# Attention and mixture of experts: routed results scattered to token order instead of gathered, and the result updated in place

**Profiler page.** The page is one execution under the profiler, slowest core; times in us unless marked ns, Lnnn a source line. Parts: engine busy times, 40 slices in busy tenths (PEclk is TensorE's granted clock), DMA queues, the critical chain, the costliest instruction groups (busy, mean ns, idle before and its releaser), DMA issues.

```text
span 900.7 us, 24375 instructions
## 1 busy us (share of the span) xinstructions
PE 787.6 (87%) x8205; PEld 553.7 (61%) x8205; DVE 570.2 (63%) x1195; ACT 423.2 (47%) x811; POOL 409.1 (45%) x436
## 2 busy tenths in 40 slices
PE   5689888899999874459999999999999999997882
PEld 5577767777777652236666666666666666654442
DVE  5889879898988953289833333333333333368785
ACT  4455556576666532114444444444444444445452
POOL 4023336676877765760199992000000000248783
PEclk9899999999999996759999999999999999999996
DMA  7523333354443537534111111111111111236664
GB/s 234 119 62 102 85 85 108 109 154 118 145 120 110 142 132 262 198 111 146 45 50 58 60 60 60 59 61 56 58 60 60 60 60 54 86 98 186 195 189 130
DMA packets 71382, 96.56 MB, mean 107 GB/s; under 512 B 8800, under 2 KB 58080, under 8 KB 71264
## 3 DMA queue, kind: packets, MB, share of 16 engines
q1 hardware_dynamic: 58560, 68.78, 25.6%
q0 software_dynamic: 6528, 17.83, 6.0%
q10 hardware_dynamic: 6176, 8.40, 2.9%
HBM read 63.25 MB, written 31.72 MB: 105 GB/s over the span
## 4 chain that ended last, share of the span: by engine, by line
PE 42%; POOL 6%; issue 5%; DVE 4%; DMA 2%; another core or an unknown queue 2%; ACT 1%; SPq 0%; POOLq 0%; ACTq 0%; DVEq 0%
PE bank L1230 24%; PE bank L1240 12%; POOL ya L1494 5%; PE bank L1221 4%; PE bank L1215 2%; DMA ya<-ys_scratch,pos_all 1%; POOL rsc L1500 1%; DMA xt<-xs_scratch 1%; DVE tb L1355 1%; POOL xs_scratch L561 0%; DVE tb L1351 0%; ACT lnc L1312 0%; DVE tb L1353 0%; DVE gg L1447 0%
## 5 line engine op out<-in xcount | busy, mean ns | idle before, releaser
L1230 PE MATMUL bank<-W,xh 128*128 (+1 forms) x832 | 254.0, 388 | 21.2 <-DVE xl L1436 20.2
L1494 POOL DMA_INDIRECT ya<-ys_scratch,pos_all x64 | 64.7, 1011 | 251.2 <-DMA ys_scratch<-yo 233.7
L1429 DVE TENSOR_TENSOR gl<-bank,gh 128x512 f16<-128x512 f32 x104 | 71.7, 689 | 167.5 <-ACT gh L1280 156.6
L1230 PE MATMUL bank<-W,xl 128*128 (+1 forms) x416 | 160.9, 387 | 0.0
L1240 PE MATMUL bank<-W,gh 128*128 (+1 forms) x832 | 143.4, 274 | 0.0
L1230 PEld LDWEIGHTS bank<-W,xh 128*128 128x128 f16 x832 | 81.4, 100 | 82.1 <-DVE xl L1436 24.8
L1447 DVE SCALAR_TENSOR_TENSOR gg<-sl,w_scale,bank 128x512 f32<-128x512 f32 x104 | 77.5, 746 | 70.8 <-PE bank L1230 49.6
L1240 PE MATMUL bank<-W,gl 128*128 (+1 forms) x416 | 114.0, 274 | 0.0
L561 POOL DMA_INDIRECT xs_scratch<-xn,posi x64 | 93.1, 1454 | 31.5 <-issue 19.6
L1240 PEld LDWEIGHTS bank<-W,gh 128*128 128x128 f16 x832 | 82.2, 99 | 32.3 <-issue 1.1
L1280 ACT ACTIVATE gh<-bank 128x512 f16<-128x512 f32 x104 | 62.1, 597 | 72.0 <-PE bank L1221 57.2
(11 more groups left out here) (176 smaller groups left out, 1327.4 us busy)
## 6 DMA issues: line engine op xcount, KB each, us to landing
W<-gate_scratch SPq DMA_DIRECT2D x64, 256.0 KB
xt<-xs_scratch SPq DMA_DIRECT2D x104, 128.0 KB
ys_scratch<-yo SPq DMA_DIRECT2D x72, 128.0 KB, 1.7
W<-in_L_ffn_ew_dram ACTq DMA_DIRECT2D x15, 512.0 KB, 4.1
W<-in_L_ffn_ew_dram SPq DMA_DIRECT2D x9, 512.0 KB, 8.6
x_in<-in_L_attn_x_dram SPq DMA_DIRECT2D x16, 256.0 KB, 4.1
x_scratch<-x SPq DMA_DIRECT2D x16, 256.0 KB
xs_scratch<-xn SPq DMA_DIRECT2D x16, 256.0 KB, 3.0
```

What stands on the lines that cost most here:

```text
L1230: last = mm(dst[t.side][:, :], a[t.side][:, k, :], W16[:, e, m, s, k * H:(k + 1) * H], start=(n == 0), stop=(n == 3 * KC - 1))
L1429: V.tensor_tensor(gl[u.side][:, :, :].rearrange("p c t -> p (c t)"), pGT[:, :], gh[u.side][:, :, :].rearrange("p c t -> p (c t)"), ALU.sub ...
L1494: pool.indirect_dma_start(ya[c.side][b][k][:, :], None, ys_d[:, :], bass.IndirectOffsetOnAxis(ap=pos_all[:, c.index, n:n + 1], axis=0)).th ...
```

**Starting point.**

- median of three runs: 898.05 us
- profiled execution: its own time, its span: 902.67 us, 900.7 us
- mean granted clock of TensorE: 0.952
- busy: TensorE, VectorE, ScalarE, GpSimd: 787.6, 570.2, 423.2, 409.1 us
- gathers of the combining steps, 64 on GpSimd: 64.7 us, mean 1011 ns
- residual add on VectorE, 16, line 1422: mean 692 ns
- weight splits on GpSimd from 430 to 600 us, lines 1463 to 1469: 98.6 us

**Reference program.**

```python
x = x + layernorm(linear_attention(layernorm(x)))     # x: 2 x 2048 x 256, float32
h = layernorm(x)
top_v, top_i = top_k(h @ gate_w, 2)                   # 8 experts, 2 for each token
w = softmax over the two chosen, 0 elsewhere
out = sum_e swiglu(h, ew1[e], ew2[e], ew3[e]) * w[..., e]
out = out + swiglu(h, sw1, sw2, sw3)                  # shared expert, hidden size 512
x = x + layernorm(out)
```

**Patch.** Order of the results, and where the attention output is kept.

The row that phase A scatters grows by four floats. One holds the place of the token in a list of pairs (token, choice), one the expert of the second choice. ScalarE reads both back from each routed tile; GpSimd forms the target row from them, and scatters the tile's result into a tensor that is in token order. Results wait in a ring of 28 slots that shares its memory with the shared tiles and the mix buffers. The mix then loads one plain block for each step. Phase A stores x1 in the result itself, and the normalised mix is added to it by a DMA that GpSimd issues. VectorE no longer looks up the rows of all choices.

```diff
+    DX = D + 4
+    RING, LANES = 28, 4
-        ys_d = nc.dram_tensor("ys_scratch", [RT * P, D], F32).ap()
-        x1_d = nc.dram_tensor("x1_scratch", [TOK, D], F32).ap()
+        yt_d = nc.dram_tensor("yt_scratch", [TOPK * (TOK + LANES * P), D], F32).ap()
...
-                sp.dma_start(x1_by_step[s], x1[s % 2][:, :, :]).then_inc(x1_stored[s % 2], 16)
+                sp.dma_start(out_by_step[s], x1[s % 2][:, :, :]).then_inc(x1_stored[s % 2], 16)
...
             def scatter(s):      # phase A, GpSimd
                 need(pool, S["pos_ready"], s // BATCH + 1)
                 need(pool, S["xn2_ready"], B * (s + 1))
+                pool.tensor_copy(xn2[s % XB][:, :, D:D + 2], tag_all[:, s]).then_inc(S["tag_ready"], 1)
+                need(pool, S["tag_ready"], s + 1)
...
             # phase B, ScalarE, after xh of tile t + 1
+                    if is_routed(u):
+                        e = expert_of(act, u)
+                        act.activation(tag[:, u.index - EARLY, 0:1], xt[u.side][:, D:D + 1], ACT.Copy)\
+                           .then_inc(T["tag_ready"], 1)
+                        act.activation(tag[:, u.index - EARLY, 1:2], xt[u.side][:, D + 1:D + 2], ACT.Identity,
+                                       bias=away9[:, e]).then_inc(T["tag_ready"], 1)
...
-                        due_dma(act, yo_stored, u + -(EARLY + 2))
-                        dst = yo[u.side][:, :]
+                        need_rows(act, u.index - EARLY - RING)
+                        dst = ysh[:, EARLY + (u.index - EARLY) % RING, :]
...
-                    due(act, U["oc_ready"], 1, c + -2, 1)
+                    due_dma(act, out_stored, c + -2)
...
             # phase B, SyncE
-                c, ended = step_at(t + -1), step_at(t + -3)
...
+                c = step_at(t + 2)
                 if c:
+                    if c.index == 0:
+                        for j in range(RT - LANES, RT):
+                            need_rows(sp, j)
+                    due(sp, U["mix2"], B, c + -2, B)
+                    sp.dma_start(ya[c.side].rearrange("p b k d -> p b (k d)"), yt_by_step[c.index])\
+                      .then_inc(ya_loaded[c.side], 16)
...
-            def rows_of_choices():
...
-            def residual(c):
...
-                V.tensor_tensor(x_, lnc[c.side][:, :, :], x_, ALU.add).then_inc(U["oc_ready"], 1)
...
             # GpSimd, after the weight splits
-            def gather(c):
-
-                due_dma(pool, ya_loaded, c + -2, B * TOPK)
-                due(pool, U["mix2"], B, c + -2, B)
+            def scatter(t):
+                j = t.index - EARLY
+                need(pool, T["tag_ready"], 2 * (j + 1))
+                need(pool, T["dest_ready"], j)
+                pool.tensor_scalar(second[:, :], tag[:, j, 1:2], 0.0, None, ALU.is_equal)\
+                    .then_inc(T["second_ready"], 1)
+                need(pool, T["second_ready"], j + 1)
+                pool.tensor_scalar(dest[:, j:j + 1], tag[:, j, 0:1], spare[:, j % LANES:j % LANES + 1], second[:, :],
+                                   ALU.min, ALU.add).then_inc(T["dest_ready"], 1)
+                need(pool, T["dest_ready"], j + 1)
+                due(pool, T["yo_ready"], 1, t, 1)
+                need_rows(pool, j - LANES)
                 settle(pool)
-                for b in range(B):
-                    for k in range(TOPK):
-                        n = b * TOPK + k
-                        pool.indirect_dma_start(ya[c.side][b][k][:, :], None, ys_d[:, :], bass.IndirectOffsetOnAxis(
-                            ap=pos_all[:, c.index, n:n + 1], axis=0)).then_inc(ya_loaded[c.side], 16)
+                pool.indirect_dma_start(yt_d[:, :], bass.IndirectOffsetOnAxis(ap=dest[:, j:j + 1], axis=0),
+                                        ysh[:, EARLY + j % RING, :], None).then_inc(yt_stored[j % LANES], 16)
...
+            def finish(c):
+                due(pool, U["lnc_ready"], B, c, B)
+                pool.dma_start(out_by_step[c.index], lnc[c.side][:, :, :], accum_op=ALU.add)\
+                    .then_inc(out_stored[c.side], 16)
+
+            for n in range(2):
+                pool.wait_ge(x1_stored[n], 16 * C // 2)
+            for t in range(EARLY, T0):
+                scatter(Step.of(t))
             for c in range(C):
                 rstd(Step.of(c))
-                if c + 2 < C:
-                    gather(Step.of(c + 2))
+                if c > 0:
+                    finish(Step.of(c - 1))
+            finish(Step.of(C - 1))
```

More of the change, by code:

```diff
@@ L99, in sb @@
             return ctx.enter_context(nc.sbuf_tensor(name, shape, dt))
-        xs_d = nc.dram_tensor("xs_scratch", [ROWS, D], F32).ap()
-        ys_d = nc.dram_tensor("ys_scratch", [RT * P, D], F32).ap()
-        x1_d = nc.dram_tensor("x1_scratch", [TOK, D], F32).ap()
+        xs_d = nc.dram_tensor("xs_scratch", [ROWS, DX], F32).ap()
+        yt_d = nc.dram_tensor("yt_scratch", [TOPK * (TOK + LANES * P), D], F32).ap()
+        out_by_step = out.rearrange("b (c p) d -> c p b d", p=P)
         bank = [ctx.enter_context(nc.psum_tensor(f"bank{n}", [P, 512], F32)) for n in range(8)]
@@ L118, in sandwich_kernel @@
         tab = sb("tab", [1, 2, RT], I32)
-        choice_all = sb("choice_all", [P, C, B * TOPK])
-        place_all = sb("place_all", [P, C, B * TOPK])
         iota8 = sb("iota8", [P, E])
+        away9 = sb("away9", [P, NE])
         capoff = sb("capoff", [P, E])
@@ L125, in sandwich_kernel @@
         pad_row = sb("pad_row", [P, E], U32)
-        zrow = sb("zrow", [P, D])
+        zrow = sb("zrow", [P, DX])
+        spare = sb("spare", [P, LANES])
         tile_f = sb("tile_f", [1, RT])
@@ L202, in sandwich_kernel @@
         x1 = [sa(f"x1_{n}", [P, B, D]) for n in range(2)]
-        xn2 = [sa(f"xn2_{n}", [P, B, D]) for n in range(XB)]
+        xn2_all = sa("xn2_all", [P, XB, B, DX])
+        xn2 = [xn2_all[:, n] for n in range(XB)]
         xn2T = sa("xn2T", [P, KC, B * P])
@@ L212, in sandwich_kernel @@
         slot = sa("slot", [P, E, NB])
+        choice_all = sa("choice_all", [P, C, B * TOPK])
+        place_all = sa("place_all", [P, C, B * TOPK])
+        tag_all = sa("tag_all", [P, C, B, 2])
         posi = sa("posi", [P, C, B * TOPK], U32)
@@ L228, in sandwich_kernel @@
                  " rstdo_ready ln_ready x1_ready x1_stats rstd2_ready xn2_ready xn2T_done xn2T_ready gate_done"
-                 " lg_ready top_ready chosen_ready prefix_done slot_ready pos_ready").split()
+                 " lg_ready top_ready chosen_ready prefix_done slot_ready pos_ready tag_ready").split()
         S = {n: sem(n) for n in names}
-        CONSTANTS = 16
+        CONSTANTS = 21
         VINIT = 12
@@ L348, in store_x1 @@
                 need(sp, S["x1_ready"], s + 1)
-                sp.dma_start(x1_by_step[s], x1[s % 2][:, :, :]).then_inc(x1_stored[s % 2], 16)
+                sp.dma_start(out_by_step[s], x1[s % 2][:, :, :]).then_inc(x1_stored[s % 2], 16)
             def store_xn2(s):
                 need(sp, S["xn2_ready"], B * (s + 1))
-                sp.dma_start(xs_by_step[s], xn2[s % XB][:, :, :]).then_inc(xs_stored[s % XB], 16)
+                sp.dma_start(xs_by_step[s], xn2[s % XB][:, :, 0:D]).then_inc(xs_stored[s % XB], 16)
             load_x(0)
@@ L452, in norm_x1 @@
                 need(act, S["xn2T_done"], s - XB + 1)
-                normalise(xn2[s % XB], [x1[s % 2][:, b, :] for b in range(B)], rs2[s % 2], sh2[s % 2], "xn2_ready")
+                normalise(xn2[s % XB][:, :, 0:D], [x1[s % 2][:, b, :] for b in range(B)], rs2[s % 2], sh2[s % 2], "xn2_ready")
             def turn_y(s):
@@ L521, in pool_a @@
                                     base=DH - 1, pattern=[[DH, GH]], channel_multiplier=-1))
+            link(pool.iota(away9[:, :], pattern=[[-1, NE]], base=1, channel_multiplier=0,
+                           allow_small_or_imprecise_dtypes=True))
             link(pool.iota(iota8[:, :], pattern=[[1, E]], base=0, channel_multiplier=0,
@@ L530, in pool_a @@
             link(pool.memset(zrow[:, :], 0.0))
+            link(pool.memset(zrow[:, D:D + 1], float(2 ** 20)))
+            link(pool.iota(spare[:, :], pattern=[[TOPK * P, LANES]], base=TOPK * TOK, channel_multiplier=TOPK,
+                           allow_small_or_imprecise_dtypes=True))
+            link(pool.iota(tag_all[:, :, :, 0], pattern=[[TOPK * P, C], [TOPK * SEQ, B]], base=0, channel_multiplier=TOPK,
+                           allow_small_or_imprecise_dtypes=True))
+            link(pool.memset(xn2_all[:, :, :, D + 2:DX], 0.0))
             assert made[0] == CONSTANTS
@@ L954, in choose @@
                               mi[:, steps, :, 0:TOPK].rearrange("p c b k -> p (c b) k")).then_inc(rt, 1)
-                need(dve, rt, 6 * q + 1)
+                need(dve, rt, 7 * q + 1)
+                V.tensor_copy(tag_all[:, steps, :, 1], choice_all[:, steps, :].rearrange("p c (b k) -> p c b k", k=TOPK)[:, :, :, 1])\
+                 .then_inc(rt, 1)
                 need(dve, S["pos_ready"], q)
```

(101 more changed lines are left out.)

14 lines of the change are left out of this document (4 added, 10 removed).

**Estimate beforehand.** From about 800 us GpSimd was taken to bound the kernel at 6.1 us a combining step; 898 less 12 for the gathers plus 1 of small costs gave 887, leaned to 886 us, range 873 to 902.

**After the run.** Faster: a run takes 4.0% less time than it did.

The changed kernel took 861.8 us (median of 10 runs, 856.81 to 872.71) against 898.24 us (median of 10, 893.13 to 902.21): ratio 0.9595, 95% interval 0.9558 to 0.9632. That is 36 us less, three times what was forecast.

What follows compares the result with a forecast made beforehand.

Steps and rivals of the forecast that it cites:

- GpSimd's gathers set the pace: Combining steps from about 800 us on: four gathers and one rstd cost GpSimd 6.1 us a step; TensorE's own pace 4.5.
- The size of that term: Combining stretch without gathers: 5.1 to 5.2 us a step with VectorE's waits; 13 x 0.95, about 12 us saved.
- The sum: Whole kernel: 898 - 12 + 1 = 887 us, leaning to 886 as the mix loads in one piece.
- What was hidden, as forecast: Routed tiles: scatters of two or three us fit GpSimd's idle time; silu's 0.9 us slack a tile keeps TensorE full.
- The way to the other side: Adding store over 5 us starves TensorE, 6.5 us a step; tag reads add 7 us: 910 us; slower given 0.13.
- the other small costs: Tagging of xn2, five more constants and an adding store that ends later: 1 us or so altogether.

**Why the prediction was wrong.**

The main cause of the measured 36 us is two gains of about equal size, of which 12 us of one were forecast and nothing of the other. In the profiled executions the changed kernel is 39.5 us shorter behind attention: 19.3 us in the combining stretch and 20.9 us in the first twelve tiles.

**What bounds the end.** The prediction held that GpSimd's gathers set the pace in the combining stretch, 6.1 us a step. That was right: with plain loads, issued by SyncE, in place of the gathers, the pace fell to 5.5 us and the stretch from 109.1 to 99.2 us.

**The size of that term.** The prediction put the new pace at 5.1 to 5.2 us, VectorE's 4.4 us of work and an allowance of 0.7 to 0.8 us for waits, for a gain of 13 times 0.95, about 12 us. This is one step that failed. The 13 tiles that had gone at 6.1 us took 4.8 us each in the changed kernel, 17.0 us less in all. VectorE's work was as forecast, 4.4 us a tile (27.36 of 30 us busy), but its waits were 0.4 us. A gap of 7.7 us beside the first gathers, which became 4.6 when they went, gave another 2.3 us. So the stretch gave 19.3 us. The kernel with plain loads shows 9.9 of them as the price of the gathers on GpSimd. The other 9.4 came with the rest of the change there: no residual add on VectorE, no reload of x1, one load for the mix and not four, the store turned into an adding one. Which of these counted isn't shown. With plain loads VectorE was busy 27.78 of 30 us and TensorE waited 9.8 us for its rows behind the added loads; in the changed kernel TensorE itself is busy 29.09 of 30 us.

**What was not looked at.** The sum had no term for the change of phases, from attention to the experts, where the kernel before spent 84.7 us on its first twelve tiles; the last seven of them take 4.7 us each, with or without the change. That is the larger miss, and a step that failed too: the tagging, a tiny copy on GpSimd before each four scatters of token rows, stood in the sum as a cost of part of 1 us. The change shortened these tiles to 63.8 us, and the tagging had a large part in it. While GpSimd issues indirect DMAs in a long row, one every 1.26 us, the engines that wait for TensorE go on late, up to 10.8 us after the recorded end of the matmul; the copy breaks up the row. With such a copy alone added to the kernel before, the twelve tiles took 70.8 us; with scattered rows of 1040 bytes and not 1024, and no copy, 83.1; with VectorE's lookups of all choices, which the change removes, put back into the changed kernel 64.3. So of the 20.9 us, 12 to 14 are shown to come with the copy, by one profile (70.8 us, against 83.0 to 84.7 in three kernels without it); the times of that kernel (888.94 us against 901.15) point the same way but aren't clear of noise. This includes the blocking of VectorE's operations on the row tables by GpSimd's first weight split, since the tables come before the split once the engines are held less; with only the split made to wait for the tables the twelve tiles took 77.1 us, 7.6 less. The last 7 us, from 70.8 to 63.8, were not settled. In part they may be one of those lookups: beside the split it took 4.79 us in the kernel with the copy.

The Trainium skill, in "SBUF — State Buffer", section "SBUF: two separate sides", says that VectorE and GpSimd share one pair of ports, which the operation that starts first holds to its end while the other stands still, if VectorE's is in a two-port mode, or has two inputs in SBUF while GpSimd's reads SBUF. By that rule a table operation of 72 elements that meets a split ends only when the split's operation does. The trace agrees: 3.06, 2.65 and 6.00 us in the kernel before, and 0.22, 0.22 and 0.18 us when the split was made to wait. Other operations of VectorE are not held: a reduction took 3.34 us beside the split, as without it, and the 23 gg that ran beside splits in the kernel before took 746 to 749 ns, with 725 to 749 elsewhere.

**What was hidden, as forecast.** The scatters kept up with the tiles. The reads of the tags on ScalarE moved its silu (VectorE's product after it, gg, waits for ScalarE 32.0 us in 39 tiles, where it had waited for TensorE), and TensorE stayed full, 250.00 of 250 us.

**The way to the other side.** The prediction's way to a slower kernel was an adding store that takes over 5 us to land and starves TensorE. It did not come about: the stores took 4.2 to 5.8 us, 4.7 in the median, and ScalarE waited 2.9 us in all for them, in 32 operations. The end behind the last tile grew by 2.4 us, where 1 us was allowed for this and the other small costs together. GpSimd at the end of the changed kernel:

```profile
844.90 0.70 POOL L1507 TENSOR_TENSOR rsc<-vec,half_neg 128x2 f32<-128x2 f32 x1 [1.90 <-DVE vec L1423]
845.56 1.22 POOL L1512 DMA_DIRECT2D out_dram<-lnc  x1
847.55 1.21 POOL L1512 DMA_DIRECT2D out_dram<-lnc  x1 [0.77 <-ACT lnc L1334]
```

The last store is issued at 847.55, and its issue ends at 848.76; the span ends at 856.4, 7.6 us later.

**What to carry to other kernels.**

When an engine that sets the pace is relieved, work out how full each of the others is, the queue of loads too, before adding an allowance for waits. Add up the tiles of a stretch at their undisturbed pace before asking what a change does: twelve tiles of 4.7 us that take 85 us say that 28 us lie there for whatever touches the timing. And look at what a new, harmless instruction stands between.

**What the runs showed of the hardware that was not expected.**

A long row of indirect DMAs from GpSimd, one every 1.26 us, goes along with engines that wait for TensorE being released up to 10.8 us after the recorded end of the matmul. Gaps of 7.1 to 17.8 us from one tile's gg to the next one's stood at the change of phases in all eight profiles. One of 7.7 us was also there at the first gathers of the combining stretch, at about 790 us, in the kernel before; without the gathers it was 4.6. A pause of 0.7 us after every fourth scatter shortened the hold-up, and moving eight scatters moved a part of it. A gap of 7.1 us stayed where no row was longer than four, so the length of the row isn't all of it. Busy DMA engines alone don't bring it: in the changed kernel TensorE was busy 10.00 of 10 us at a DMA share of 0.96 (360 to 370 us). Nor does it need them: in the kernel before TensorE was busy 5.74 of 15 us at a share of 0.32 (370 to 385 us). The queues that bring instructions moved one packet of 0.01 MB from 355 to 385 us there, which gives no sign of a wait for code. What in the chip connects the two was not found. Whether TensorE itself stood still or only its signals came late can't be told from the records, whose ends are modelled.
